# A graph diffusion layer in two stages: messages in runs of four edges through DRAM

**Profiler page.** How to read it: one execution, slowest core, us unless ns; L and a number is a source line. 1 busy time by engine, 2 the same in 40 slices (tenths; PEclk the granted TensorE clock), 3 DMA queues, 4 the chain that set the end, 5 groups by cost and what they waited for, 6 DMA issues and landing times.

```text
span 17081.0 us, 132528 instructions
## 1 busy us (share of the span) xinstructions
PE 9285.9 (54%) x40031; PEld 6538.3 (38%) x40031; DVE 6216.8 (36%) x10223; ACT 2452.9 (14%) x4154; POOL 11999.3 (70%) x12535
## 2 busy tenths in 40 slices
PE   6504555555568865555445554455544555459744
PEld 3403443343423354444333333343433334334433
DVE  9601111111278876223442233422334223340234
ACT  0011111111157632110001100011000110005200
POOL 5777777777777773777767777677776777750476
PEclk8755565565689997556555565555655555569755
DMA  1101212212133332322121222212212212127422
GB/s 38 23 20 46 53 51 53 53 51 53 41 81 106 100 83 81 105 53 53 53 54 53 53 53 53 55 53 53 53 53 55 53 53 53 53 94 298 168 53 55
DMA packets 580524, 1137.37 MB, mean 67 GB/s; under 512 B 255483, under 2 KB 314703, under 8 KB 553554
## 3 DMA queue, kind: packets, MB, share of 16 engines
q0 software_dynamic: 400832, 721.39, 16.5%
q1 hardware_dynamic: 175490, 406.63, 6.7%
q10 hardware_dynamic: 3600, 1.51, 0.1%
HBM read 815.62 MB, written 333.94 MB: 67 GB/s over the span
## 4 chain that ended last, share of the span: by engine, by line
POOL 65%; issue 23%; PE 7%; DVE 4%; DMA 1%; ACT 0%; DVEq 0%; POOLq 0%; ACTq 0%
POOL rows_work L580 54%; POOL list_f L558 5%; POOL rows_work L591 4%; PE ps L1453 4%; PE ps L1347 2%; POOL list_r L558 1%; DVE onehot L968 1%; DVE rows_work L984 1%; DVE H L1164 1%; DMA rows_work<-table,rows_F 0%; PE ps L1331 0%; PE ps L1280 0%; DVE rows_work L1000 0%; PE ps L1364 0%; PE ps L1353 0%
## 5 line engine op out<-in xcount | busy, mean ns | idle before, releaser
L1347 PE MATMUL ps<-rows_work,onehot 128*128 (+1 forms) x22880 | 5195.5, 398 | 6295.4 <-DVE rows_work L984 4161.1
L1347 PEld LDWEIGHTS ps<-rows_work,onehot 128*128 128x128 f32 x22880 | 4486.7, 290 | 7502.7 <-issue 7489.9
L580 POOL DMA_INDIRECT rows_work<-table,rows_F x5824 | 5514.7, 947 | 2147.9 <-issue 1772.2
L580 POOL DMA_INDIRECT rows_work<-table,rows_R x3328 | 3155.4, 948 | 1014.2 <-issue 1011.8
L644 ACT COPY rows_work<-ps 128x1188 f32 x880 | 1011.3, 1149 | 10052.7 <-PE ps L1353 10051.1
L968 DVE TENSOR_TENSOR onehot<-ps,list_F 128x512 f32<-128x512 f32 x1760 | 1127.0, 681 | 2813.1 <-PE ps L1347 2813.0
L1331 PE MATMUL ps<-naught 128*128 128x396 bf16 x4290 | 1603.5, 507 | 632.5 <-issue 631.9
L580 POOL DMA_INDIRECT rows_work<-rel_table,rows_F x832 | 788.4, 948 | 985.2 <-DMA rel_table<-list_R 731.9
L984 DVE TENSOR_TENSOR rows_work<-rows_work,list_F 128x512 f32<-128x512 f32 x832 | 580.9, 698 | 2315.1 <-DMA rows_work<-table,rows_F 2315.1
L984 DVE TENSOR_TENSOR rows_work<-rows_work,list_R 128x512 f32<-128x512 f32 x832 | 578.7, 697 | 1813.3 <-DMA rows_work<-table,rows_R 1813.3
L558 POOL DMA_INDIRECT list_f<-list_F,rows_work x831 | 815.2, 981 | 371.2 <-issue 252.9
(11 more groups left out here) (228 smaller groups left out, 5723.4 us busy)
## 6 DMA issues: line engine op xcount, KB each, us to landing
rel_table<-list_R SPq DMA_DIRECT2D x196, 1024.0 KB, 3.8
rows_work<-table,rows_F POOLq DMA_INDIRECT x5824, 2.5
gat_rows<-rows_work SPq DMA_DIRECT2D x220, 264.0 KB, 2.1
rows_work<-gat_rows SPq DMA_DIRECT2D x220, 264.0 KB, 2.7
rows_work<-table,rows_R POOLq DMA_INDIRECT x3328, 2.5
spread_r<-node_r SPq DMA_DIRECT2D x49, 416.0 KB
rows_work<-gat_table,rows_work POOLq DMA_INDIRECT x880, 2.6
rows_work<-rel_table,rows_F POOLq DMA_INDIRECT x832, 2.5
```

Of the source, the lines that this page charges most:

```text
L580: pool.indirect_dma_start(out=ring3[:, t % RING_TILES, 0:FEAT], out_offset=None, in_=from_table, in_offset=bass.IndirectOffsetOnAxis(ap=ro ...
L1347: ins = mm(into, onehot[:, s, :], of, start=False, stop=True, skip_group_check=True)
```

**Old kernel.**

| | us |
|---|---|
| time, median of 3 | 20,758.12 |
| span of the profiled execution, first to last instruction | 17,081.0 |
| GpSimd (POOL) busy | 11,999.3 (70%) |
| TensorE matmul (PE) busy | 9,285.9 (54%), mean granted clock 0.644 |
| VectorE (DVE) busy | 6,216.8 (36%) |
| ScalarE (ACT) busy | 2,452.9 (14%) |
| DMA | 1,137.37 MB, mean 67 GB/s |

**Reference program.**

```python
src2 = jnp.concatenate([src, dst])          # each edge is used in both directions
dst2 = jnp.concatenate([dst, src])
e2 = jnp.concatenate([e, e], axis=0)
e_sum = jax.ops.segment_sum(e2, dst2, num_segments=N)
e2 = e2 / e_sum[dst2]
...
e3 = jnp.where((src3 == dst3)[:, None, None], 0.0, e3)   # no self loops
def f(y):
    return jax.ops.segment_sum(y[src3] * e3, dst3, num_segments=N)
k1 = f(x)
k2 = f(x + dt * k1 / 3)
k3 = f(x + dt * (k2 - k1 / 3))
k4 = f(x + dt * (k1 - k2 + k3))
y = x + dt * 0.125 * (k1 + 3 * (k2 + k3) + k4)
```

**Patch.** List R is no longer a list of tiles by source block. Edges are sorted by cells, a cell being a pair of source block and target block, and each cell is filled up to runs of four edges; 128 runs make a group, and there are 270 groups. Two orders of the same runs are kept, by source block (list 1) and by target block (list 2); list 2 is made from list 1 by 270 indirect DMAs. An evaluation has two directions, and each direction has two stages. In the first, TensorE multiplies one-hot matrices with the block of node values held in SBUF, which gives the messages of a group in PSUM; VectorE scales them by the edge weights, and they are written to DRAM in their order. In the second, one indirect DMA for each group gathers 128 runs of 2 KB in the other order, and TensorE sums them with one-hot matrices of their targets. The one-hot matrices of the first stage are made in the first evaluation, stored in DRAM as bf16, loaded again later, and widened to f32 by ScalarE. The first direction's sums run together with the second direction's messages; the other two stages run alone. In the setup, the second count and rank by block falls away, and a count of cells and a rank in cells, 105 chunks of 8 columns, comes in ahead of the scatter of list 1; `spread_nodes` (49 DRAM copies) falls away.

The diff, cut to its core:

```diff
 
-SUMS = ["sage0 F", "sage1 F", "sage2 F", "gat F",
-        "rk0 F", "rk0 R", "rk1 F", "rk1 R", "rk2 F", "rk2 R", "rk3 F", "rk3 R", "rel F"]
...
+TABLES = {"sage0": WHOLE, "sage1": SEVENTHS, "sage2": SEVENTHS, "gat": SEVENTHS, "peak": WHOLE, "rk0": WHOLE}
+
+
+RUN = 4
+GROUP = P * RUN
+CELLS = BLOCKS * BLOCKS
+GPW = 3
+WIN = -(-(((EDGES + (RUN - 1) * CELLS) // RUN) // P + BLOCKS) // GPW)
+GROUPS = GPW * WIN
+SLOTS1 = GROUPS * RUN
...
+            def load_onet(s, w):
+
+                W1 = WIN * s + w
+                if W1 >= ONETS:
+                    sp.wait_ge(onet_up, GPW * (W1 - ONETS + 1))
+                if s < 2:
+                    if W1 >= ONETS:
+                        sp.wait_ge(onet_stored[W1 % ONETS], 16 * (W1 // ONETS))
+                    of = near_dram[s].rearrange("q e -> (q e)")[w * GPW * GW:(w + 1) * GPW * GW].partition_broadcast(P)
+                else:
+                    of = onet_dram[s % 2][w]
+                sp.dma_start(onet_b[W1 % ONETS], of).then_inc(onet_landed[W1 % ONETS], 16)
+
...
+            def messages_out(s):
+
+                key = "FR"[s % 2]
+                messages_begin(s)
+                for w in range(WIN):
+                    W1 = WIN * s + w
+                    if s < 2:
+                        sp.wait_ge(onet_made, W1 + 1)
+                        sp.dma_start(onet_dram[s][w], onet_b[W1 % ONETS]).then_inc(onet_stored[W1 % ONETS], 16)
+                    if w + 2 < WIN:
+                        load_onet(s, w + 2)
+                    sp.wait_ge(messages_scaled, GPW * (W1 + 1))
+                    sp.dma_start(rows_dram[key].rearrange("(w g p) n -> w p g n", g=GPW, p=P)[w],
+                                 staging[:, W1 % STAGES, :].rearrange("p (g n) -> p g n", g=GPW)).then_inc(rows_written[W1 % STAGES], 16)
 
...
+            def scatter_list_2():
+
+                nc.gpsimd.iota(own_i, pattern=[[P, GROUPS]], base=0, channel_multiplier=1).then_inc(own_numbers, 1)
+                pool.wait_ge(list_2_rows, 1)
+                for g in range(GROUPS):
+                    pool.indirect_dma_start(out=list_2, out_offset=bass.IndirectOffsetOnAxis(ap=to_list_2[:, g:g + 1], axis=0),
+                                            in_=LAY[0][:, g * RUN * REC_W:(g + 1) * RUN * REC_W], in_offset=None).then_inc(list_2_scattered, 16)
+
+            def run_gathers(r):
+
+                n = 1 - r % 2
+                pool.wait_ge(other_named, 1)
+                if r == 0:
+                    pool.wait_ge(near_stored, 32)
+                rows_all_written(pool, r)
+                for g in range(GROUPS):
+                    G2 = GROUPS * r + g
+                    if G2 >= RING2:
+                        pool.wait_ge(group_summed, G2 - RING2 + 1)
+                    pool.indirect_dma_start(out=ring2[:, G2 % RING2, :], out_offset=None, in_=rows_dram["FR"[r % 2]],
+                                            in_offset=bass.IndirectOffsetOnAxis(ap=to_other[n][:, g:g + 1], axis=0)
+                                            ).then_inc(runs_landed[G2 % RING2], 16)
+
...
+            def keep_turned(t):
+                act.wait_ge(cell_turned, t + 1)
+                turned_ps = ps[0:BLOCKS, 0:2, :].rearrange("p k f -> p (k f)")
+                nc.scalar.copy(cell_t16, turned_ps).then_inc(cell_kept, 1)
+                nc.scalar.copy(cell_t32[t % 2], turned_ps).then_inc(cell_kept, 1)
+
+            def mask_same(t):
+                act.wait_ge(cell_same, t + 1)
+                nc.scalar.activation(cell_before, ps[:, 2:4, :].rearrange("p k f -> p (k f)"), ACT.Relu).then_inc(cell_masked, 1)
+
...
+            def widen(s):
+
+                for g in range(GROUPS):
+                    G1, W1 = GROUPS * s + g, WIN * s + g // GPW
+                    if g % GPW == 0:
+                        if s < 2:
+                            act.wait_ge(onet_made, W1 + 1)
+                        else:
+                            act.wait_ge(onet_landed[W1 % ONETS], 16 * (W1 // ONETS + 1))
+                    if G1 >= 2:
+                        act.wait_ge(messages_made, G1 - 1)
+                    nc.scalar.copy(onet_f[G1 % 2], onet_b[W1 % ONETS][:, g % GPW * GW:(g % GPW + 1) * GW]).then_inc(onet_up, 1)
+
...
+            def split_chunk(t):
+
+                if t >= 2:
+                    dve.wait_ge(cell_turned, t - 1)
+                for key, into in (("F", cell_db[t % 2]), ("R", cell_sb[t % 3])):
+                    v.tensor_tensor(into.rearrange("p (c b) -> p c b", b=BLOCKS),
+                                    hi_f[key][:, t * CC:(t + 1) * CC].unsqueeze(2).to_broadcast([P, CC, BLOCKS]),
+                                    numbers_ps[:, 0:BLOCKS].unsqueeze(1).to_broadcast([P, CC, BLOCKS]), ALU.is_equal).then_inc(cell_split, 1)
...
+            def run_of_chunk(t):
+
+                dve.wait_ge(cell_prefixed, t + 1)
+                if t:
+                    dve.wait_ge(cell_totalled, t)
+                v.tensor_tensor(cell_runs[t % 2][:, :, 0, :], ps[cells, 6, 0:CW].rearrange("p (c b) -> p c b", b=BLOCKS),
+                                TOTAL.unsqueeze(1).to_broadcast([BLOCKS, CC, BLOCKS]), ALU.add).then_inc(cell_run, 1)
+                dve.wait_ge(cell_run, t + 1)
+                v.tensor_tensor(TOTAL, TOTAL, ps[cells, 6, CW:CW + BLOCKS], ALU.add).then_inc(cell_totalled, 1)
+
...
+            def choose(t):
+
+                dve.wait_ge(cell_ranked, t + 1)
+                if t:
+                    dve.wait_ge(cell_chosen, t)
+                for k in range(2):
+                    half = slice(k * CC // 2, (k + 1) * CC // 2)
+                    v.tensor_tensor(cell_sel[:, half], ps[:, 4 + k, 0:CW].rearrange("p (c d b) -> p c d b", d=2, b=BLOCKS),
+                                    cell_sb[t % 3].rearrange("p (c b) -> p c b", b=BLOCKS)[:, half].unsqueeze(2).to_broadcast([P, CC // 2, 2, BLOCKS]),
+                                    ALU.mult).then_inc(cell_read, 1)
+                dve.wait_ge(cell_read, 2 * (t + 1))
+                v.tensor_reduce(cell_pos[:, t * CC:(t + 1) * CC, :].rearrange("p c d -> p (c d)"),
+                                cell_sel.rearrange("p c d b -> p (c d) b"), AX, ALU.add).then_inc(cell_chosen, 1)
...
             st(v.tensor_tensor(X[:, :, :], X[:, :, :], H[:, :, :], ALU.add))
 
-            st(v.memset(sums_flat[:, BLOCKS * AUX:], 0.0))
             st(v.tensor_copy(numbers_ps, iota[:, :]))
...
-            for k in range(4):
-                if k:
-                    table_at(dve, f"rk{k}")
...
+            def make_onet(s, w):
+
+                W1 = WIN * s + w
+                dve.wait_ge(onet_landed[W1 % ONETS], 16 * (W1 // ONETS + 1))
+                v.tensor_scalar(onet_b[W1 % ONETS], onet_b[W1 % ONETS], part[:, 0:1], None, ALU.is_equal).then_inc(onet_made, 1)
...
+            def scale_messages(s, g):
+
+                G1, W1 = GROUPS * s + g, WIN * s + g // GPW
+                dve.wait_ge(messages_made, G1 + 1)
+                if g % GPW == 0 and W1 >= STAGES:
+                    dve.wait_ge(rows_written[W1 % STAGES], 16 * (W1 // STAGES))
+                into = staging[:, W1 % STAGES, g % GPW * GW:(g % GPW + 1) * GW]
+                v.tensor_tensor(into.rearrange("p (j h c) -> p j h c", j=RUN, h=HEADS), ps[:, G1 % 3, :].rearrange("p (j h c) -> p j h c", j=RUN, h=HEADS),
+                                records_of(s % 2)[:, g, :, 2:].unsqueeze(3).to_broadcast([P, RUN, HEADS, HC]), ALU.mult).then_inc(messages_scaled, 1)
...
+            def members_of_group(r, g):
+
+                G2 = GROUPS * r + g
+                if G2 >= 3:
+                    dve.wait_ge(group_summed, G2 - 2)
+                v.tensor_tensor(member_f[G2 % 3].rearrange("p (j e) -> p j e", j=RUN), numbers_ps.unsqueeze(1).to_broadcast([P, RUN, P]),
+                                records_of(1 - r % 2)[:, g, :, 0].unsqueeze(2).to_broadcast([P, RUN, P]), ALU.is_equal).then_inc(members_made, 1)
...
+            def add_groups(r, w, firsts, extras):
+
+                W2 = WIN * r + w
+                dve.wait_ge(group_summed, GPW * (W2 + 1))
+                if W2:
+                    dve.wait_ge(group_added, W2)
+                of = ps[:, 3 + W2 % 2, :]
+                if r < 2:
+                    xs = accx_flat[:, bass.ds(extras[w % 8], GPW * HEADS)]
+                    st(v.tensor_tensor(xs, xs, of[:, GPW * FEAT:WSUM], ALU.add), False)
+                into = acc_flat[:, bass.ds(firsts[w % 8], GPW * FEAT)]
+                v.tensor_tensor(into, of[:, 0:GPW * FEAT], into, ALU.add).then_inc(group_added, 1)
...
+            def messages_alone(s):
+
+                if s < 2:
+                    make_onet(s, 0)
+                    make_onet(s, 1)
+                for g in range(GROUPS):
+                    if s < 2 and g % GPW == 0 and g // GPW + 2 < WIN:
+                        make_onet(s, g // GPW + 2)
+                    if s and g == GROUPS // 4:
+                        st(v.memset(rows_work[:, acc_at:], 0.0))
```

(174 more changed lines are left out.)

687 lines of the change are left out of this document (485 added, 202 removed).

**Estimate beforehand.** GpSimd's gathers were taken to bound the diffusion layer: 8.3 ms falling to 6.4 saves 1.9 ms, the setup loses 0.4 ms, and 3.7 ms outside the span stay or shrink a little, giving 18,900 us (17,400 to 20,300).

**Outcome.** Change in run time: -11.3%.

The changed kernel takes 18,428.9 us (18,387.26 to 18,430.79, four runs) against 20,770.42 us of the kernel before: ratio 0.8868, 95% interval 0.8855 to 0.888, faster by 2,341 us.

The account below looks back on a forecast made before the run.

Parts of the forecast that it names:

- 1.9 ms saved in the layer: Diffusion layer: falls from 8.3 ms of gathers to 6.4 ms, so 1.9 ms are saved.
- 0.4 ms lost in the setup: Setup: chained rank chunks and cell count cost 0.9 ms, about 0.4 ms fall away, first SAGE layer waits: 0.4 ms lost.
- GpSimd's gathers were the bound: Old diffusion layer: 6,656 gathers, 1.25 us each with idle issue, all on the path while TensorE and VectorE wait.
- another engine would take over: New diffusion layer: only 2,160 gathers remain, 2.7 ms at 1.25 us, so another engine sets the pace.
- 0.215 at full clock: TensorE, diffusion layer: 17,280 products of 128 columns, 0.215 us each at clock 1.00 (3.7 ms), 0.42 near 0.57 (7.3 ms).
- the forecast reckoned with 299: Joint groups: each moves about 640 KB, 2.1 us at the relational product's 299 GB/s.
- The size of the old layer: Diffusion layer before: 6,656 gathers at 1.25 us make 8.3 ms.
- The step that kept 3.7 ms "outside the span": Time outside the trace's span: 3.7 ms stay, or a little less, since fewer indirect DMAs are issued.
- The new layer: Diffusion layer after: 270 x 5.2 us x 4 = 5.6 ms, plus some 0.8 ms, 6.4 ms in all.
- 0.8 ms of extras: Diffusion layer: first evaluation's narrow products and one-hots, and drains between stages, add some 0.8 ms.
- the joint group: Diffusion layer: about 2.4 us a joint group, with a clock between the two levels; 1.4 us for either stage alone.
- The way to a slower kernel: Clock stays low: joint groups 3.6 us, single 1.9, layer 8.0 ms, time near 21,700 us; slower at chance 0.14.

**Why the forecast came out, and where it missed.**

The main cause of the gain is the number of GpSimd's indirect gathers in the diffusion layer, 2,160 in place of 6,656. The layer fell from 9,845 to 6,897 us. With one gather of four left in the old kernel the layer took 4,047 us, so nothing else held it near 9.8 ms; with the new kernel's 2 KB runs fetched as four rows of 512 B, the same bytes into the same places, the layer took 14,721 us and the kernel 26,163 us, slower than before the change. The indirect DMAs have 128 rows each in both, so whether the instructions or the rows in them count was not told apart. GpSimd's own time for a gather doesn't depend on its bytes here: 945 ns for 128 runs of 2 KB, 947 ns for 128 rows of 512 B.

The Trainium skill (Perfetto Trace Analysis, "What 'DMA-bound' means") says that an issuing engine whose track is solid with DMA slices is generating descriptors, not moving data, and that large descriptors help then. The traces agree as to GpSimd's time, 945 to 947 ns at either size, with the gathers of the old layer 1.25 us apart when nothing else waited.

The forecast was 18,900 us (17,400 to 20,300), the measured time 18,429 us. The number came out nearer than its steps, which is in part luck. The prediction's own terms, 1.9 ms saved in the layer and 0.4 ms lost in the setup, make 20,758 - 1,900 + 400 = 19,258 us; the forecast takes 358 us more off, for which it names only that fewer indirect DMAs are issued. The layer in fact gave 1.05 ms more than forecast, and the setup lost up to 0.12 ms more. Point by point:

- That GpSimd's gathers were the bound and that another engine would take over was right. In the joint groups of evaluations 2 to 4, where one direction's sums run with the other's messages, TensorE is busy 99% of the time at a granted clock of 1.00 (484 of 490 us in the second), with 0.22 us a product where the forecast had 0.215 at full clock. The DMA engines are full there too, at a share of 0.98 to 0.99, and move 345 to 348 GB/s where the forecast reckoned with 299. The sums that run alone are still paced by GpSimd in the main, with 1.25 us from gather to gather in the median; the mean of 1.47 holds waits for TensorE to free one of the ring's eight places, 70 us in 54 waits in the second evaluation.
- The size of the old layer was wrong: 1.25 us a gather and 8.3 ms were taken from a trace of 17,081 us, while the measured time was 20,758. In a trace as long as the measured time a gather takes 1.48 us in the mean, and the layer 9,845 us. This is the largest miss: it adds 1.5 ms to the forecast's gain of 1.9 ms, of which the new layer, 0.5 ms longer than forecast, takes back a third, so that 2.95 ms are left.
- The step that kept 3.7 ms "outside the span" failed. There is no such time: the changed kernel's span is 18,427.6 of 18,429.45 us, and the second trace of the unchanged kernel spans 20,897.5 of 20,899.29. The 3.8 ms of difference between the two traces of the unchanged kernel lie in every stage with indirect DMAs. The old layer is 1.33 ms longer in the second trace, and most of that can be counted there: 259 waits of GpSimd between gathers, 1.07 ms together, in which VectorE and ScalarE stand still too, and eight of 22 to 32 us for TensorE, 0.21 ms. With the change hardly any of it is left in the later evaluations: in evaluations 2 to 4, 3.93 ms, the stretches of over 3 us in which TensorE, VectorE and ScalarE all stand still come to 35 us.
- The new layer was forecast at 6.4 ms, 1.4 ms for each evaluation and 0.8 ms of extras. The extras are the term that was mis-sized, 1.66 ms by the measure below. Evaluations 2 to 4 take 1.31 ms (the joint group 1.88 us, not 2.4), but the first 2.97 ms, 1.66 more than another. Of that, 503 us belong to the products of four columns and their clock: without them the layer took 6,394 us, and the sums that run alone went from 3.43 to 1.51 us a group. About 0.27 ms more, an estimate, lie where the forecast has no term: in the first 332 us of the layer GpSimd still scatters the second order of the runs (list 2), TensorE is busy for 36, VectorE for 17 and ScalarE for 11 us, and only 20 of 270 groups of messages get done, which at the 3.09 us a group after it would take 62 us. The rest goes in the main with the making of the one-hot matrices, where VectorE waits for node numbers from DRAM (565 us between 9,650 and 10,680 us, in the first messages). Both shares were read from the trace, and not tried.
- The setup was forecast to lose 0.4 ms, as the count and rank in cells take longer than what they replace, and lost 0.4 to 0.52, the spread of the same code in three kernels. GpSimd waits 836 us for the places of the edges' second list, 305 before. A chunk of the rank took 6.8 us, where the forecast had estimated 7.
- The way to a slower kernel, TensorE at its low clock throughout, was real for a whole stage only in the first evaluation's sums alone, at 0.50; the messages alone ahead of them had 0.63.

In sum, 2,948 us came from the layer, about 520 went to the setup, and the other stages moved by less than 20 us each.

**What to carry to other kernels.**

Count indirect DMAs, not bytes: where the issuing engine's row is full, a layout that lets one gather fetch four times as much per index can pay even if, as here, the DMA engines move 2,182 MB in place of 1,137 and the layer has 17,280 matrix products in place of 7,040. Ask next what the new bound costs in its first pass, when what later passes reuse is still being made: here the first of four evaluations took 2.3 times as long as each of the others. And when a trace's span and the measured time differ by a fifth, take the missing time as part of the stages until another trace says where it is.

**What was not expected.**

- TensorE was recorded as busy for 900 of 900 us and yet had a granted clock of 0.50, its lower level (1.2 GHz), in the first evaluation's sums alone, where products of 128 columns alternate with products of four. Ahead of it, in the joint groups, which hold the same narrow products with messages between them, it had 0.98. Without the narrow products the stage had 0.89. The chain of waits of the changed kernel there (a pair of half products each; L2074 is the narrow one):

```profile
11952.08 0.64 PE ps L2076 x2
...
11953.56 0.22 PE ps L2074 x2
11953.78 0.63 PE ps L2076 x2
```

- Two traces of the same kernel differ by 3.8 ms of 20.9. In the longer one, and in the SAGE layers of the changed kernel and of every later run, GpSimd's gathers come at 1.25 us with a wait of 4 to 5 us about every 34 us, and under scatters the other engines stand still for 15 to 48 us at a time. Those waits aren't the ring being full: in the old layer the products that GpSimd would wait for had ended before 259 of 267 of them. In evaluations 2 to 4 of the changed kernel, 1.31 ms each, hardly any of it is left. What makes the engines stand still isn't settled; no run tried it.
